# First layer of a Strassen-Winograd feed-forward kernel: where a scale factor is applied, and the order of sums, loads and evictions

### What does this kernel compute?

```python
# x: 16384 tokens x 1024; layernorm, then an attention stand-in, then the feed-forward part
x = x + _L0_attn_ref(_layernorm(x), W, bias)      # h = x W^T + bias, cumulative sum over the 1024 outputs
x = x + _L0_ffn_ref(_layernorm(x), ...)
def _L0_ffn_ref(x, w1_w, w1_s, w2_w, w2_s, h1_w, h1_s, h2_w, h2_s, w3_w, w3_s):
    h = silu(_tlin(x, w1_w, w1_s)) * _tlin(x, w2_w, w2_s)      # 1024 -> 4096, the first layer
    h = gelu(_tlin(h, h1_w, h1_s))                             # 4096 -> 4096
    h = gelu(_tlin(h, h2_w, h2_s))                             # 4096 -> 4096
    return _tlin(h, w3_w, w3_s)                                # 4096 -> 1024
# _tlin(x, w, s) = (x w^T) * s, one factor for each output row; the weights are -1, 0 or 1
```

### What does the change do?

In the first layer the factor s2 moves from VectorE to ScalarE. ScalarE now writes silu(C11) to a float32 buffer as soon as product 2 has ended and makes the gate of it with a Copy scaled by s2; it scales C22 in place with another Copy, after VectorE's eviction. VectorE's evictions of Q, C22 and C21 become one addition each, 1024 wide, with the unscaled S1. The weight sum S3 of a group is made at the end of the pair before that group, S2 behind the eviction of C22. GpSimd issues the loads of the group after next ahead of its two multiplications instead of behind both. The T sums of the next layer's operand are made in other pieces (all in pairs 10 to 15, up to eight blocks of 512 in one instruction, in both chunks), and the centering of chunk 1's second norm is spread over pairs 3, 4, 5, 6 and 8. The hunks left out rename waits and declare the new semaphores.

```diff
@@ -111,9 +111,10 @@
                               T3=_o["T1"], T2=_o["B21"], T4=_o["T3"], free=(_o["B22"], _o["T4"]))
 
 
-H1_PARTS = ({8: (0, 2), 9: (2, 4), 10: (4, 6), 11: (6, 8), 12: (8, 10), 13: (10, 12), 14: (12, 13), 15: (13, 15),
-             16: (15, 16)},
-            {pr: (pr - 1, pr) for pr in range(1, 17)})
+H1_PARTS = {10: [(3, 0, 8)], 12: [(2, 0, 8)], 13: [(3, 8, 12)], 14: [(2, 8, 12), (1, 0, 8)],
+            15: [(1, 8, 12), (3, 12, 15), (2, 12, 15), (1, 12, 15)], 16: [(3, 15, 16), (2, 15, 16), (1, 15, 16)]}
+
+NORM_PARTS = {3: (0, 1), 4: (1, 3), 5: (3, 4), 6: (4, 6), 8: (6, 8)}
 SPILL_PARTS = ((0, 8), (8, 15))
 H23_PARTS = {3: (8, 15, 16), 2: (8, 16), 1: (16,)}
 
...
@@ -325,11 +326,11 @@
         def big(c, j):
             return f32(sl[PLACES[c, "h1"]["T4"]], 4096 * j, C)
 
+        def gate0_f(c):
+            return big(c, 1)
+
         def s1_big(c):
             return big(c, 0)
-
-        def s1s_big(c):
-            return big(c, 1)
 
         def u2_big(c):
             return big(c, 2)
...
@@ -531,15 +532,23 @@
 
                         e.wait_ge(s_x1[0], 128)
                         e.wait_ge(s_x1[1], 128)
-                    e.wait_ge(v_c22, doubled(n))
+                    q = NQ * c + p // 2
+                    if p % 2 == 1:
+                        e.wait_ge(s_pe, PE_AT["P", n, 7])
+                        load(q + 2, 2)
+                        load(q + 2, 0)
+                        e.wait_ge(s_pe, PE_AT["P", n, 3])
+                        load(q + 2, 1)
+                    e.wait_ge(v_c22, n + 1)
                     e.wait_ge(a_c12, hidden_upto(n) + 2 * pairs_upto(n))
                     for h, name in enumerate(("B12", "B22")):
                         e.tensor_tensor(opnd(c, "h1", name, p), half(gate1, h), half(c22_big, h), MUL).then_inc(g_u1, 1)
-                    e.wait_ge(v_c21, doubled(n))
+                    if p % 2 == 1:
+                        e.wait_ge(s_pe, PE_AT["P", n, 4])
+                        load(q + 2, 3)
+                    e.wait_ge(v_c21, n + 1)
                     for h, name in enumerate(("B11", "B21")):
                         e.tensor_tensor(opnd(c, "h1", name, p), half(gate0, h), half(c21_big, h), MUL).then_inc(g_u0, 1)
-                    if p % 2 == 1:
-                        refill(NQ * c + p // 2)
                 for i in range(16, NU):
                     refill(group_of(NU * c + i))
 
...
@@ -607,14 +616,14 @@
                     pass
                 elif p == 2:
                     e.wait_ge(a_s1, plain_upto(n))
-                    if layer_of(n % NU) in ("w12", "w3"):
-                        e.wait_ge(a_s1s, 2 * pairs_upto(n) + outs_upto(n))
+                    if layer_of(n % NU) == "w3":
+                        e.wait_ge(a_s1s, outs_upto(n))
                 elif p == 7:
                     e.wait_ge(v_u2, n + 1)
                 elif p == 3:
-                    e.wait_ge(v_q, doubled(n))
+                    e.wait_ge(v_q, n + 1)
                 else:
-                    e.wait_ge(v_c22, doubled(n))
+                    e.wait_ge(v_c22, n + 1)
 
             def first_layer(c, pr):
                 n = NU * c + pr
...
@@ -836,55 +842,55 @@
                 if n:
                     e.wait_ge(a_c12, hidden_upto(n - 1) + 2 * pairs_upto(n - 1))
                 e.tensor_tensor(u2_big(c), B[:, :], s1_big(c), ADD).then_inc(v_u2, 1)
-                if pr % 2 == 0:
+                if pr == 0:
                     weight_sum(group_of(n), 3)
                 e.wait_ge(s_pe, PE_AT["P", n, 5])
-                e.wait_ge(a_s1s, 2 * pairs_upto(n) + outs_upto(n))
-                for h in range(2):
-                    e.scalar_tensor_tensor(half(q_big(c), h), half(D, h), scale2(pr, h), half(s1s_big(c), h),
-                                           MUL, ADD).then_inc(v_q, 1)
+                e.tensor_tensor(q_big(c), D[:, :], s1_big(c), ADD).then_inc(v_q, 1)
                 if pr % 2 == 0:
                     weight_sum(group_of(n), 4)
                 else:
                     weight_sum(group_of(n) + 1, 1)
-                    weight_sum(group_of(n) + 1, 2)
                 e.wait_ge(s_pe, PE_AT["P", n, 7])
-                e.wait_ge(v_q, doubled(n))
+                e.wait_ge(v_q, n + 1)
                 if n:
                     e.wait_ge(g_u1, 2 * pairs_upto(n - 1))
                 if pr == 0 and c:
                     for b in range(4):
                         e.wait_ge(s_out[b], 64)
-                for h in range(2):
-                    e.scalar_tensor_tensor(half(c22_big, h), half(B, h), scale2(pr, h), half(q_big(c), h),
-                                           MUL, ADD).then_inc(v_c22, 1)
+                e.tensor_tensor(c22_big, B[:, :], q_big(c), ADD).then_inc(v_c22, 1)
+                if pr % 2:
+                    weight_sum(group_of(n) + 1, 2)
                 e.wait_ge(s_pe, PE_AT["P", n, 3])
                 e.wait_ge(v_u2, n + 1)
                 e.tensor_tensor(u2_big(c), D[:, :], u2_big(c), ADD).then_inc(v_c12, 1)
                 e.wait_ge(s_pe, PE_AT["P", n, 4])
                 if n:
                     e.wait_ge(g_u0, 2 * pairs_upto(n - 1))
-                for h in range(2):
-                    e.scalar_tensor_tensor(half(c21_big, h), half(B, h), scale2(pr, h), half(s1s_big(c), h),
-                                           MUL, ADD).then_inc(v_c21, 1)
+                e.tensor_tensor(c21_big, B[:, :], s1_big(c), ADD).then_inc(v_c21, 1)
                 if pr == 15:
                     weight_sum(group_of(n) + 1, 4)
+                if pr % 2:
                     weight_sum(group_of(n) + 1, 3)
 
-                if pr in H1_PARTS[c]:
-                    hidden_sums(c, *H1_PARTS[c][pr])
+                for part in H1_PARTS.get(pr, []):
+                    hidden_sums(c, *part)
                 if pr == 15:
-                    hidden_sums(c, *H1_PARTS[c][16])
-
-            def hidden_sums(c, k0, k1):
+                    for part in H1_PARTS[16]:
+                        hidden_sums(c, *part)
+
+            def hidden_sums(c, t, k0, k1):
                 e.wait_ge(g_u1, 2 * (16 * c + k1))
                 e.wait_ge(g_u0, 2 * (16 * c + k1))
-                if k0 == 0 and c == 0:
-                    e.wait_ge(s_xnst, 16)
-                    e.wait_ge(s_pe, PE_AT["LN", 2, 1, 1])
-                t3(c, "h1", k0, k1)
-                t2(c, "h1", k0, k1, T_NO[3, c, 0, k1])
-                t1(c, "h1", k0, k1)
+                if t == 3:
+                    if k0 == 0 and c == 0:
+                        e.wait_ge(s_xnst, 16)
+                        e.wait_ge(s_pe, PE_AT["LN", 2, 1, 1])
+                    t3(c, "h1", k0, k1)
+                elif t == 2:
+                    t2(c, "h1", k0, k1, T_NO[3, c, 0, k1])
+                else:
+                    e.wait_ge(v_T[2], T_NO[2, c, 0, k1])
+                    t1(c, "h1", k0, k1)
 
             def hidden(n):
                 c, i = divmod(n, NU)
...
@@ -1115,10 +1121,10 @@
                     if c == 0 and pr == 1:
                         for h in range(2):
                             variance(2, 1, h)
-                    if c == 0 and 3 <= pr <= 6:
-                        for i in range(2 * (pr - 3), 2 * (pr - 2)):
+                    if c == 0 and pr in NORM_PARTS:
+                        for i in range(*NORM_PARTS[pr]):
                             center(2, 1, i)
-                        for i in range(2 * (pr - 3), 2 * (pr - 2)):
+                        for i in range(*NORM_PARTS[pr]):
                             scaled(1, i)
                 for i in range(16, NU):
                     n = NU * c + i
...
@@ -1166,23 +1172,30 @@
                 e.wait_ge(a_ln, ln_no(k, c, h))
                 e.activation(v if k == 1 else half(rbf[c], h), v, AF.Exp, scale=cst[:, 1:2]).then_inc(a_exp, 1)
 
+            def scale2(pr, h):
+                return s2_sb[:, 2 * pr + h: 2 * pr + h + 1]
+
             def first_layer(c, pr):
                 n = NU * c + pr
                 A = bank_of(n, 1)
                 e.wait_ge(s_pe, PE_AT["P", n, 1])
                 if n:
                     e.wait_ge(v_u2, n)
-                    e.wait_ge(v_c21, doubled(n - 1))
+                    e.wait_ge(v_c21, n)
                 e.activation(s1_big(c), A[:, :], AF.Copy).then_inc(a_s1, 1)
+                e.wait_ge(s_pe, PE_AT["P", n, 2])
                 for h in range(2):
-                    e.activation(half(s1s_big(c), h), half(A, h), AF.Copy,
-                                 scale=s2_sb[:, 2 * pr + h: 2 * pr + h + 1]).then_inc(a_s1s, 1)
-                e.wait_ge(s_pe, PE_AT["P", n, 2])
+                    e.activation(half(gate0_f(c), h), half(A, h), AF.Silu,
+                                 scale=s1_sb[:, 2 * pr + h: 2 * pr + h + 1]).then_inc(e_c11, 1)
+
                 if n:
                     e.wait_ge(g_u0, 2 * pairs_upto(n - 1))
+                e.wait_ge(e_c11, doubled(n))
                 for h in range(2):
```

(22 more changed lines are left out.)

### Where does the old version spend its time?

One profiled execution on the slowest core, in us unless ns is written; L12 is line 12 of the kernel. 1 busy time (PEld: TensorE's weight loads), 2 busy tenths in 40 slices (PEclk: granted clock), 3 DMA queues, 4 the chain that ended last, 5 costly groups with the idle time before them and its releaser, 6 DMA issues.

```text
span 2342.9 us, 28789 instructions; the slowest of 8 cores (2330.6 to 2342.9 us)
## 1 busy us (share of the span) xinstructions
PE 2240.8 (96%) x10256; PEld 1002.0 (43%) x10256; DVE 1182.7 (50%) x1259; ACT 454.1 (19%) x647; POOL 357.5 (15%) x484
## 2 busy tenths in 40 slices
PE   5987889999999999999989998999999999999998
PEld 2433334444444444444434443444444444444444
DVE  7868886333334533333646898432333533333364
ACT  4543332111111111111002333111111111111100
POOL 0023442100000010000002444200010010100000
PEclk9999999999999999999999999999999999999999
DMA  7833545655648555564984433645455664554684
GB/s 235 169 65 50 104 76 99 104 99 93 110 82 174 90 99 104 91 112 81 207 184 95 88 74 72 117 81 109 94 96 108 144 120 83 106 97 91 116 192 123
DMA packets 87693, 259.95 MB, mean 111 GB/s; under 512 B 10497, under 2 KB 25857, under 8 KB 86274
## 3 DMA queue, kind: packets, MB, share of 16 engines
q0 software_dynamic: 50688, 184.57, 45.6%
q1 hardware_dynamic: 36002, 73.42, 10.8%
q10 hardware_dynamic: 864, 0.10, 0.0%
HBM read 408.00 MB, written 34.60 MB: 189 GB/s over the span
## 4 chain that ended last, share of the span: by engine, by line
PE 78%; DVE 8%; DMA 6%; issue 4%; SPq 1%; POOL 1%; ACT 1%; DVEq 0%; ACTq 0%; POOLq 0%
PE ps L677 70%; PE ps L635 6%; DMA raw<-w 2%; DMA raw<-w3w 2%; PE ps L592 1%; DVE sl L844 1%; DMA sl<-xT 1%; DVE sl L819 1%; DVE sums L778 1%; POOL sl L540 1%; DVE sl L810 1%; DMA sl<-sp 1%; SPq L414 1%; DVE tmp L859 1%; DVE sl L815 1%
## 5 line engine op out<-in xcount | busy, mean ns | idle before, releaser
L677 PE MATMUL ps<-sl,raw 128*128 128x512 bf16 x4608 | 1020.8, 380 | 13.1 <-DVE sl L1003 9.7
L677 PE MATMUL ps<-sl,sums 128*128 128x512 bf16 x3456 | 769.9, 379 | 2.2 <-DVE sums L784 1.6
L677 PEld LDWEIGHTS ps<-sl,raw 128*128 128x128 bf16 x4608 | 450.2, 98 | 560.6 <-issue 18.6
L677 PEld LDWEIGHTS ps<-sl,sums 128*128 128x128 bf16 x3456 | 337.2, 98 | 411.5 <-issue 4.5
L635 PE MATMUL ps<-sl,raw 128*128 128x512 bf16 x1024 | 239.7, 385 | 45.2 <-DVE tmp L859 19.5
L899 DVE TENSOR_TENSOR tmp<-ps,tmp 128x512 f32<-128x512 f32 x60 | 41.5, 692 | 378.5 <-PE ps L677 378.5
L635 PE MATMUL ps<-sl,sums 128*128 128x512 bf16 x768 | 178.8, 383 | 10.5 <-DVE sums L794 6.6
L506 POOL DMA_DIRECT2D raw<-h2w x128 | 67.5, 530 | 706.0 <-PE ps L677 706.0
L635 PEld LDWEIGHTS ps<-sl,raw 128*128 128x128 bf16 x1024 | 98.4, 98 | 178.3 <-issue 70.6
L506 POOL DMA_DIRECT2D raw<-h1w x128 | 67.9, 535 | 605.1 <-PE ps L677 600.7
L1205 ACT ACTIVATE sl<-ps,sh_sb 128x512 bf16<-128x512 f32 x64 | 44.0, 687 | 594.9 <-PE ps L677 594.9
(11 more groups left out here) (104 smaller groups left out, 1211.3 us busy)
## 6 DMA issues: line engine op xcount, KB each, us to landing
raw<-h1w POOLq DMA_DIRECT2D x128, 512.0 KB, 9.2
raw<-h2w POOLq DMA_DIRECT2D x128, 512.0 KB, 8.9
raw<-w POOLq DMA_DIRECT2D x64, 512.0 KB, 10.5
raw<-w3w POOLq DMA_DIRECT2D x32, 512.0 KB, 11.6
sp<-tmp SPq DMA_DIRECT2D x120, 128.0 KB, 9.2
x1d<-sl SPq DMA_DIRECT2D x16, 512.0 KB, 4.9
sl<-sp SPq DMA_DIRECT2D x8, 1024.0 KB, 8.6
sl<-sp SPq DMA_DIRECT2D x8, 896.0 KB, 11.5
```

The lines of the kernel that those rows point to most:

```text
L677: m = e.matmul(one_bank(n, p), lhs(group_of(n), p)[:, k * P:(k + 1) * P], opnd(c, layer_of(i), RHS[p], k), start=(opens and k == 0), stop= ...
```

### How long did it take before?

| | before |
|---|---|
| measured time, median of 3 (range) | 2350.34 us (2347.37 to 2352.52) |
| the profiled execution: time; span of its slowest core | 2344.49 us; 2342.9 us |
| spans of the eight cores | 2330.6 to 2342.9 us |
| TensorE busy (share of the span) | 2240.8 us (96%) |
| VectorE, ScalarE, GpSimd busy | 1182.7 us (50%), 454.1 us (19%), 357.5 us (15%) |
| TensorE matmuls of the first layer (L635) on raw blocks: busy, idle before | 239.7 us, 45.2 us |
| the same on weight sums: busy, idle before | 178.8 us, 10.5 us |
| TensorE matmuls of the later layers (L677): busy, idle before | 1020.8 + 769.9 us, 13.1 + 2.2 us |
| VectorE busy in 40 us stretches of the first layer | 22.2 to 36.4 us (chunk 0), 33.7 to 35.9 us (chunk 1) |
| ScalarE busy in the same stretches of chunk 1 | 14.0 to 14.6 us |
| granted TensorE clock in 40 us stretches of chunk 0's first layer | 0.96, 0.91, 0.96, 1.00, 1.00 |

### What was predicted before the run?

TensorE sets the first layer's time but idles 55.7 us, mostly for VectorE; 42 us were to go and about 2 come back, so 2350 less 40 gives about 2310 us, 2299 to 2328 in 8 of 10 cases.

### What happened to the run time?

Change in run time: -1.2%.

| | time, us (median) | ratio to the kernel before, 95% interval |
|---|---|---|
| before (first comparison) | 2352.52 (2347.37 to 2357.8) | |
| changed, first comparison | 2329.64 (2313.07 to 2340.20) | 0.9884, 0.9835 to 0.9934 |
| changed, second comparison | 2313.87 (2313.28 to 2315.57) | 0.9851, 0.9834 to 0.9868 |

The kernel became faster by 1.2% and, measured again, by 1.5%. Executions in which the cores of one die ran at a visibly lower clock, and took over 2400 us, are left out of all figures in this document. The forecast was 2310 us, 2299 to 2328; the first median lies 1.6 us above the range, the second inside it. The kernel before took 2352.52 us in the first comparison and 2350.34 us in the measurement that the forecast started from; 0.9884 of 2350.34 us is 2323.1 us, inside the range.

A forecast was written before the change was run, and what follows sets the result against it.

The forecast's parts named there:

- 2 to come back: First layer: about 2 us return as new short waits behind the long T sums and the second norm's centering.
- the wait for VectorE's eviction C22: TensorE's idle time ahead of the first layer's matmuls, behind C22's eviction: some 17 of 19.5 us to go.
- the wait for the weight sum S3: TensorE's idle time in the first layer behind S3, counted together with S4: 18 of 20.2 us to go.
- that for S4: TensorE's idle time in the first layer behind S4, counted together with S3: 18 of 20.2 us to go.
- The wait for ScalarE: TensorE's idle time ahead of the first layer's matmuls, behind ScalarE: half of 6.3 us to go.
- the other waits: The remaining 9.7 us of TensorE's idle time ahead of the first layer's matmuls: 4 us to go.
- more important is the order: First layer: S2 no longer ahead of C22, S3 no longer ahead of Q, matters more than shorter evictions; no separate size.
- the factor's saving: VectorE, first layer: scaled evictions of 2 x 0.746 = 1.49 us become plain ones of 1.21 us, 0.8 us less per pair.
- The rival that the prediction named as the strongest: S3 and long T sums beside GpSimd's multiplications delay each of 32 pairs by 1.4 us, 45 us in all: 2355 us.

### Why was the prediction right in direction and near in size, and wrong in its cause?

**The main cause of the measured gain** is that VectorE, which was busy 35.9 of 40 us in the first layer and held TensorE up, has less to do. That alone gives 25 of the 35 us. With only the factor moved to ScalarE, which turns three pairs of scaled evictions (1.41 us a pair, two overlapping instructions of 0.746 us) into three plain ones of 1.22 us, the kernel took 2328.65 us, 20 us less than before (ratio 0.9914). With only the long T sums (sums for the next layer's operand) and the new spread of the centering it took 2337.3 and 2338.4 us, 11 us less. With both it took 2324.19 us, 25 us less. The last 10 us came only when the new order of the weight sums S1 to S4 and the early weight loads were added together. VectorE's busy time in chunk 1 fell from 35.7 to 31.4 us of 40 in the changed kernel, means of four stretches on core 1.

**The size was near, in part by luck.** Forecast were 42 us of TensorE's idle time in the first layer to go and 2 to come back; the second measurement of the changed kernel gave 2313.87 us, 35 us less than before. In the profiled executions that idle time fell by 31.6 us, from 55.7 to 24.1. Of the terms, the wait for VectorE's eviction C22 went from 19.5 to 1.2 us (17 forecast to go), the wait for the weight sum S3 from 13.6 to 1.3 us, but that for S4 only from 6.6 to 6.0 (together 13 us where 18 were forecast), because S4 now runs beside GpSimd's multiplications and takes 2.04 us for 1.24. The wait for ScalarE lost 2.4 us (3 forecast), and the other waits grew from 9.7 to 11.7 us where 4 were to go. Two things had no term and pulled in opposite directions: the first layer's matmuls were busy for 5.7 us less, and the later layers' matmuls idle and busy for 11.5 us more.

**The range was missed by 1.6 us in the first comparison** (2329.64 us, upper bound 2328); by the ratio to the kernel before, 0.9884 of 2350.34 us, the time would be 2323.1 us and inside. There the profiled execution had two cores at a mean granted clock of 0.981 and 0.984 with spans of 2328.1 and 2316.3 us, while the four cores of the other die had 0.993 to 0.995 and 2301 to 2311 us. The low clock (0.82 from 60 to 110 us) began before the first layer, in a part that the change leaves alone. Whether a kernel with less idle time meets it more often stays open: cores with a mean clock of 0.973 to 0.985 stood in two of the four executions of the first comparison and in none of the four of the second. The prediction has no term for it.

**The step that failed is "more important is the order".** It held the moves of S2 behind C22's eviction and of S3 into the pair before for the larger part of the gain. With these moves alone the kernel gained 3 us (ratio 0.9986). The waits for C22 and S3 became a wait for U2, the next pair's first eviction: 24.5 us where it had been 5.5. I had read from the list of waits what each one cost and taken it for what each would give back; but as long as VectorE has nearly as much work in a pair (35.9 of 40 us, or 12.0 of the 13.4 us that a pair took) as TensorE (12.1 us, seven products of eight matmuls at 0.216 us, by the rows of 16 matmuls in 3.62 us of which the last takes 0.38), the lateness only shows up at another place. Added to the factor alone, the order gave nothing: 2332.87 us beside 2328.65, with overlapping intervals. The prediction also counted the factor's saving as 0.8 us a pair from 2 x 0.746 us; the two halves overlap, and it is 3 x (1.41 - 1.22) = 0.57 us, 18 us in 32 pairs, close to the 20 us measured.

**The order does count once both cuts of VectorE's work are made.** With everything of the change but the order, the kernel took 2334.4 and 2335.5 us (0.9935, interval 0.9915 to 0.9955), 21 us more than with it. In chunk 1 the order needs no early loads: with factor and T sums that chunk took 207.0 us, with the order added 199.9 us, with the early loads too 199.1 us (means over eight cores, one profiled execution each). But outside the first layer each kernel with the new order was 5 to 8 us longer than the same one without. Part of it is that the next layer's matmuls waited 4.4 to 6.5 us for GpSimd's last multiplications, without the new order 1.6 to 3.1 us (means over the cores); the rest was not traced. So in the whole time the order added to factor and T sums gives 2 us (2324.19 to 2321.81, overlapping intervals), early loads without the order cost 11 us, and both together give 10. With everything but the early loads S1 waited 24.9 us for its weights, the longest of all these kernels, and the time was 8 us longer than with them; here the intervals overlap (0.9847 to 0.9893 and 0.9834 to 0.9868), so the 8 us are likely and not sure. The prediction had no term for the loads, nor for what the order costs the next layer.

**The rival that the prediction named as the strongest is real, and its price was overrated.** It said that sums which fall on GpSimd's multiplications run at two to four times their time and would give everything back. They do run slower: a weight sum of 128 x 2048 takes 1.21 us alone and 2.19 us (median, up to 2.78) beside them, and a T sum of 128 x 4096 takes 3.29 us beside them and 2.28 alone. But the price is one of overlap and not a factor for each piece: an instruction loses mostly about 1 to 1.4 us to the 2.3 us of a pair of multiplications, long or short. Pieces of 512 paid it over and over (1.26 us for the 0.41 us that the shortest took), the long ones once, which is the likely source of the 11 us of T sums and centering. And in the order of the changed kernel it falls on S4, behind which there is slack: product 3, whose matmuls use it, waited 6.0 us for S4 in all. With the early loads and the old order it fell on S3: 2.63 us (median of chunk 1) for 1.21, and product 7 waited 11.7 us for it, 3.1 us in the kernel with factor and T sums alone.

The Trainium skill, page "GPSIMD Engine Reference", section "Specifications", says that GpSimd shares its SBUF interfaces with VectorE and that there is contention with VectorE instructions that have two SBUF inputs or run in a 2-port mode. By that rule, the traces agree: the sums (two bf16 operands from SBUF) stretched from 1.21 to 2.2 us and more, and the evictions, which read one operand from PSUM in float32, stayed at 1.22 to 1.23 us with GpSimd beside them.

**What stays open:** the centering of the second norm was not run apart from the T sums. 6.4 us of their 11 came off in chunk 1, which has no centering; how the rest divides was not measured. The kernel with the new order and the T sums but the factor in its old place was not run, and neither were the early loads with the factor alone. Why the low clock appeared in some executions of the first comparison was not settled either.

### What carries over to other kernels?

A list of waits tells where lateness shows, not what removing it gives back. First add up the work of the engine that is waited for, per period, and compare it with the period of the engine that should set the time; if the two are nearly equal, cut work (move it to an idle engine, join instructions, make pieces longer) before changing the order. When the order is changed, check for each moved instruction what then runs on GpSimd and whether the data it needs have landed: the same move was worth 3 us alone, nothing clear beside the factor (-4) or beside factor and T sums (2), and 21 us in the full change. And look at the stage behind: here the new order took 5 to 8 us there.

### What did the runs show of the hardware that I had not expected?

- A VectorE sum of two bf16 SBUF operands of 128 x 2048 takes 1.21 us alone and 2.2 to 3.1 us when a pair of GpSimd multiplications (128 x 512 bf16 each) runs beside it; a 128 x 4096 sum takes 2.28 and 3.29 us. Evictions from PSUM in float32 stay at 1.21 to 1.23 us. GpSimd pays as well: its first multiplication had a mean of 1.27 us in chunk 1 before and 1.51 us in the first profile of the changed kernel (spans on GpSimd are rough).
- Four DMA issues on GpSimd take 2.2 us (0.55 us each). With the loads issued early and the sums in their old order, one issue stands between two pairs of multiplications, delays the second pair by 0.6 us and leaves it running beside S3; that kernel was 11 us slower than the one with late loads, and TensorE's wait for S3 was 8.6 us longer (3.1 to 11.7 us). That the one issue does all of it is not shown, as all four loads were moved.
- The granted clock of one core was 0.82 in a stretch of 50 us where core 5 of the same execution had 1.00, with TensorE equally busy on both (49.65 and 49.90 of 50 us). It was a steady 0.81 (matmuls of 435 to 438 ns for 379), neither the full 2.4 GHz nor the half of it, and held beyond 160 us on cores 0 and 1 while cores 2 and 3 of the same die had 1.00.
